# Node work of layer 1 and the output sum, done as 69 tiles inside the edge passes

### Which function is being tuned?

```python
h = maximum(_layernorm(x), 0.0)
x = x + _L0(h, node_vec1, src, dst, edge_attr_4, edge_attr_12, ...)
h = maximum(_layernorm(x), 0.0)
x = x + _L1(h, src, dst, edge_attr_64, edge_attr_4, ...)
# L0: s, v = linear(h) * z (skip);  h0, h1 = linear(h) * z
#     w = silu(edge_features @ W_fc1 / sqrt(12)) @ W_fc2 / 10
#     msg = w * h[edge_src] * edge_attr;  n = segment_sum(msg, edge_dst)
#     return c_s * skip + c_x * linear(n) * z
# L1: the same with w = edge_query @ tp_weight, a cross product more, and no z
```

### Which lines change?

The node work of layer 1 is no longer a phase. It is cut into 69 tiles of 91 nodes, and tile t is done while quad t + 3 and t + 4 of edge pass 0 run: SyncE loads both halves of the sums, VectorE adds them and makes mean and variance, ScalarE takes the square root and normalises, TensorE transposes and projects into parts of the banks that the edge sums use, ScalarE copies the rows out, SyncE stores them. The output sum is cut in the same way and done in pass 1. Both layers run in one block. The node values are written to DRAM by the first phase and read back in the layout of the new tiles (X1, z1). A test on the input says that a tile's nodes are complete when its turn comes; otherwise the general path is taken, as for the windows before.

```diff
+TR = 91
+NTILE = -(-N // TR)
+LAG = 3
+HEAD = LAG + 2
+assert LAST == 1 and TR * (NTILE - 1) < N <= TR * NTILE
...
-        table = [dram(f"table{n}", (NPAD, F)) for n in range(2)]
+        table = [dram(f"table{n}", ((NPAD, NTILE * TR)[n], F)) for n in range(2)]
+        xs = dram("xs", (NPAD, F))
+        z_flat = dram("z_flat", (NPAD,))
...
+                            sp.dma_start(xs[rows, :].rearrange("(t p) f -> p t f", p=P), x_batch(q)).then_inc(xs_out, 16)
+                    sp.dma_start(z_flat.rearrange("(t p) -> p t", p=P), z_t).then_inc(zf_out, 16)
...
-        def edge_phase(L):
+        def main_phase():
...
+            def node_projected():
+                return aps[0][0:TR, 512 - 2 * F:512]
+            def node_transposed():
+                return aps[1][0:S0, F + 32:F + 32 + TR], aps[1][0:3 * V1, F + 32 + P:F + 32 + P + TR]
...
+                            def load_sums(t):
+                                b = slot(t)
+                                wait_for(sp, e.added, 0 if b else t)
+                                src = acc[n][:, tile_rows(t), :].rearrange("h p f -> p h f")
+                                sp.dma_start(accin[:, b, :, :], src).then_inc(e.acc_last if b else e.acc_in, 16)
+                            def windows_stored(t):
+                                quads = t + 2
+                                for j in range(QUAD):
+                                    waits_alone(sp, e.sum_out[j], 16 * (quads if not isinstance(t, int) or quads < NQUAD else NQUAD if j < LAST else NQUAD - 1), 16)
+                            def store_tile(t):
+                                if n == 0:
+                                    sp.wait_ge(n_row, t + 1)
+                                    sp.dma_start(table[1][tile_rows(t), :], n_rows[:, 0:F]).then_inc(e.tile_out, 16)
+                                else:
+                                    sp.wait_ge(e.added, t + 1)
+                                    sp.dma_start(out[tile_rows(t), :], x1_tile(t)).then_inc(e.tile_out, 16)
+                            def zero_next(t):
+                                if n == 0:
+                                    sp.dma_start(acc[1][:, tile_rows(t), :].rearrange("h p f -> p h f"),
+                                                 zero[0:TR, :].unsqueeze(1).broadcast_to([TR, 2, F])).then_inc(sums_zero1, 16)
...
+                            def quad(i):
+                                if within(i - LAG, 0, NTILE):
+                                    windows_stored(i - LAG)
+                                    load_sums(i - LAG)
+                                if within(i + 1, 0, NQUAD):
+                                    load_edges(i + 1, 0)
+                                    if not isinstance(i, int) or (i + 1) * QUAD + 2 < NSUP:
+                                        load_edges(i + 1, 1)
+                                if n == 0 and within(i + 3, 0, NQUAD):
+                                    load_split(i + 3)
+                                if n == 0 and within(i + 2, 0, NQUAD):
+                                    store_split(i + 2)
+                                if within(i - 1, 0, NQUAD):
+                                    for j in range(QUAD):
+                                        store_sums(i - 1, j)
+                                if within(i - LAG, 0, NTILE):
+                                    zero_next(i - LAG)
+                                if within(i - LAG - 1, 0, NTILE):
+                                    store_tile(i - LAG - 1)
...
+                        with pool.If(is_windowed(pool)):
+                            layers[0][0]()
+                            pool.wait_ge(edges[0].tile_out, 16 * NTILE)
+                            layers[1][0]()
...
+                            def node_transposes(t, packed):
+                                waits_alone(pe, n_norm, t + 1, 1, (n_hT, t), (e.agg_done, packed))
+                                to_s, to_v = node_transposed()
+                                nc.tensor.transpose(to_s, n_hn[:, 0:S0], ident[0:TR, 0:TR])
+                                nc.tensor.transpose(to_v, n_hn[:, S0:F], ident[0:TR, 0:TR]).then_inc(n_hT_ps, 1)
+                            def node_project(t, packed):
+                                wait_for(pe, e.agg_done, packed)
+                                wait_for(pe, n_row, t)
+                                pe.wait_ge(n_hT, t + 1)
+                                o = node_projected().rearrange("p (h f) -> p h f", h=2)
+                                nc.tensor.matmul(o[:, :, 0:S0], n_hTs[:, :], ra[1][:, :].rearrange("p (h f) -> p h f", h=2), start=True, stop=True)
+                                nc.tensor.matmul(o[:, :, S0:F], n_hTv[:, :], rb[1][:, :].rearrange("p (h f) -> p h f", h=2), start=True, stop=True).then_inc(n_proj, 1)
+                            def quad(i):
+                                for j in range(QUAD):
+                                    g = QUAD * i + j
+                                    if n == 0 and within(g + 2, 0, NSUP):
+                                        hidden(i + (j + 2) // QUAD, (j + 2) % QUAD)
+                                    radial_weights(i + (j + 1) // QUAD, (j + 1) % QUAD)
+                                    if n == 0 and j in (1, 2) and within(i - LAG - 1, 0, NTILE):
+                                        (node_transposes, node_project)[j - 1](i - LAG - 1, g - 1)
+                                    aggregate(i, j)
+                                    if j == 1 and within(i - 1, 0, NQUAD):
+                                        output(i - 1)
+                                    if within(g - 1, 0, NSUP):
+                                        transposes(g - 1, (j - 1) % 2, i if j == 1 else None)
...
+                            def node_std(t):
+                                wait_for(act, n_rstd, t)
+                                act.wait_ge(n_var, t + 1)
+                                act.activation(n_sd[:, :], n_ve[:, :], ACT.Sqrt).then_inc(n_std, 1)
+                            def node_norm(t):
+                                act.wait_ge(n_shift, t + 1)
+                                wait_for(act, n_hT_ps, t)
+                                act.activation(n_hn[:, :], x1_tile(t), ACT.Relu, scale=n_rs[:, 0:1], bias=n_sh[:, 0:1]).then_inc(n_norm, 1)
+                            def node_transposed_out(t):
+                                act.wait_ge(n_hT_ps, t + 1)
+                                wait_for(act, n_proj, t)
+                                from_s, from_v = node_transposed()
+                                act.activation(n_hTs[:, :], from_s, ACT.Copy)
+                                act.activation(n_hTv[:, :], from_v, ACT.Copy).then_inc(n_hT, 1)
+                            def node_row(t):
+                                act.wait_ge(n_proj, t + 1)
+                                wait_for(act, e.tile_out, 16 * t)
+                                wait_for(act, n_skip, t)
+                                act.activation(n_rows[:, :], node_projected(), ACT.Copy).then_inc(n_row, 1)
+                            def quad(i):
+                                for j in range(QUAD):
+                                    g = QUAD * i + j
+                                    if n == 0 and within(g + 2, 0, NSUP):
+                                        silu(g + 2, j % 2)
+                                    if n == 0 and j < 2 and within(i + 2, 0, NQUAD):
+                                        (split_high, split_middle)[j](i + 2)
+                                    if n == 0 and j == 2 and within(i - LAG, 0, NTILE):
+                                        node_std(i - LAG)
+                                    if n == 0 and j == 3 and within(i - LAG, 0, NTILE):
+                                        node_norm(i - LAG)
+                                    if n == 0 and j in (1, 2) and within(i - LAG - 1, 0, NTILE):
+                                        pack(g, j % 2, lambda: (node_transposed_out, node_row)[j - 1](i - LAG - 1))
+                                    else:
+                                        pack(g, j % 2)
...
+                            def add_half(t, h):
+                                x_t = x1_tile(t)
+                                if h == 0:
+                                    wait_sums_loaded(dve, e, t)
+                                else:
+                                    dve.wait_ge(e.half_added, t + 1)
+                                if n == 0:
+                                    last = dve.scalar_tensor_tensor(out=x_t, in0=accin[:, slot(t), h, :], scalar=z1[:, bass.ds(t, 1)], in1=x_t, op0=ALU.mult, op1=ALU.add)
+                                else:
+                                    last = dve.tensor_tensor(x_t, accin[:, slot(t), h, :], x_t, ALU.add)
+                                last.then_inc(e.added if h else e.half_added, 1)
+                            def node_stats(t):
```

(130 more changed lines are left out.)

1035 lines of the change are left out of this document (566 added, 469 removed).

### What did one profiled run look like?

The page is one execution under the profiler, slowest core; times in us unless marked ns, Lnnn a source line. Parts: engine busy times, 40 slices in busy tenths (PEclk is TensorE's granted clock), DMA queues, the critical chain, the costliest instruction groups (busy, mean ns, idle before and its releaser), DMA issues. The chain is left out here.

```text
span 3651.7 us, 73093 instructions
## 1 busy us (share of the span) xinstructions
PE 2818.9 (77%) x20270; PEld 1869.5 (51%) x20270; DVE 1436.9 (39%) x4326; ACT 1246.6 (34%) x6520; POOL 1667.5 (46%) x1749
## 2 busy tenths in 40 slices
PE   8877777777777877777698878888878888788884
PEld 6644455454454555545475545544545455445442
DVE  4433333333333433334353443443444334434444
ACT  4332333323333333233242333333333333333332
POOL 3354544444444554445333444444554444444441
PEclk9977867777787777777756787777887777777876
DMA  5322222222222222222251222222222222222225
GB/s 161 93 70 59 70 64 68 64 64 63 66 68 65 76 69 68 65 62 71 74 177 56 64 61 62 61 61 61 65 63 62 61 62 61 61 61 61 63 62 155
DMA packets 226728, 264.39 MB, mean 72 GB/s; under 512 B 69464, under 2 KB 186944, under 8 KB 226566
## 3 DMA queue, kind: packets, MB, share of 16 engines
q0 software_dynamic: 85280, 156.13, 15.7%
q1 hardware_dynamic: 134854, 103.78, 9.9%
q10 hardware_dynamic: 6560, 4.10, 0.4%
HBM read 215.71 MB, written 48.09 MB: 72 GB/s over the span
## 5 line engine op out<-in xcount | busy, mean ns | idle before, releaser
L946 POOL DMA_INDIRECT G<-table,idx x1662 | 1594.4, 959 | 1720.9 <-DVE idx L1200 1218.8
L821 PE MATMUL aps<-Pr,S 128*32 128x160 f32 (+1 forms) x13296 | 1084.7, 405 | 272.8 <-issue 267.8
L821 PEld LDWEIGHTS aps<-Pr,S 128*32 128x32 f32 x13296 | 550.1, 128 | 690.5 <-issue 605.8
L1092 ACT ACTIVATE agg_sb<-aps 128x64 f32<-128x64 f32 x554 | 123.7, 223 | 1758.0 <-remote 1043.4
L810 DVE TENSOR_TENSOR Pr<-wps,G 128x384 f32<-128x384 f32 x554 | 307.2, 555 | 987.9 <-PE wps L799 412.5
L1188 DVE TENSOR_TENSOR S<-eq,meta_sb 128x384 f32<-128x384 f32 x554 | 307.9, 556 | 879.2 <-remote 727.1
L808 DVE TENSOR_TENSOR Pr<-wps,G 128x288 f32<-128x288 f32 x1385 | 549.9, 446 | 0.0
L1007 PE MATMUL tps<-ident,agg_sb 128*96 128x128 f32 (+1 forms) x554 | 197.7, 357 | 407.1 <-issue 272.7
L801 PE MATMUL wps<-tp_sb,query 64*128 64x224 f32 x1662 | 468.5, 424 | 2.8 <-issue 2.8
L799 PE MATMUL wps<-fc_sb,hid 100*128 100x192 f32 x1662 | 433.8, 410 | 10.4 <-issue 10.4
L1007 PEld LDWEIGHTS tps<-ident,agg_sb 128*96 128x96 f32 (+1 forms) x554 | 79.7, 144 | 624.6 <-issue 567.4
(11 more groups left out here) (121 smaller groups left out, 1719.2 us busy)
## 6 DMA issues: line engine op xcount, KB each, us to landing
query<-query_t SPq DMA_DIRECT2D x139, 192.0 KB
G<-table,idx POOLq DMA_INDIRECT x1662
rad<-split_d SPq DMA_DIRECT2D x417, 54.0 KB
acc<-zero POOLq DMA_DIRECT2D x40, 400.0 KB, 3.6
acc<-sums SPq DMA_DIRECT2D x554, 20.0 KB
table<-rows SPq DMA_DIRECT2D x20, 400.0 KB, 2.8
accin<-acc SPq DMA_DIRECT2D x20, 400.0 KB, 4.0
accout<-acc SPq DMA_DIRECT2D x20, 400.0 KB, 5.6
```

The source lines that it names most:

```text
L821: return nc.tensor.matmul(out_ap, s_ap, p_ap[:, cols], start=start, stop=stop, tile_position=tile)
L946: pool.indirect_dma_start(out=G[:, j, c, :], out_offset=None, in_=table[n][:, :], in_offset=bass.IndirectOffsetOnAxis(ap=idx[:, j, c:c + 1 ...
```

### How long did it take before?

| | |
|---|---|
| time, median of 3 | 2455.91 us |
| span of the profiled execution | 3651.7 us |
| mean granted TensorE clock in it | 0.775 of full |
| busy in it: PE / PEld / DVE / ACT / POOL | 2818.9 / 1869.5 / 1436.9 / 1246.6 / 1667.5 us |
| DMA moved | 264.39 MB |
| node work of layer 1, in the trace | about 1810 to 1940 us |
| output sum, in the trace | about 3609 to 3651.7 us |

### Faster or slower?

The edit cost 32.7% of the run time.

The changed kernel takes 3258.85 us (median of 4 runs, 3257.07 to 3262.29) against 2455.22 us, a ratio of 1.3273, 95% interval 1.3253 to 1.3292. It is 804 us slower, where 86 us less were forecast.

What follows compares the result with a forecast made beforehand. It took the edge passes as nearly bound by GpSimd's gathers, with added work mostly hidden: 2456 - 173 + 20 + 25 + 10 + 35 = 2373, say 2370 us, range 2300 to 2450; faster 0.83, same 0.05, slower 0.12.

Steps and rivals of the forecast that it cites:

- the edge passes are nearly bound by the gathers: Both edge passes: three gathers a step, 1662 in all at 0.96 us plus 0.30 us issue, make 2092 us of about 2158.
- work put on the other engines should mostly hide: Edge passes: node work added to engines other than GpSimd, 69 tiles in pass 0, should mostly hide beside the gathers.
- 173 us for the two stages that go: Removed: the second node stage, about 130 us in which no edge moves, and the output sum, 43 us.
- 20 us at the start: Before the first product: node values (4 MB) and 6279 single factors are read again, about 20 us added.
- 25 us between the passes: Tail between the layers: last tiles run one after another before the table can be gathered, about 25 us added.
- 10 us for the last tiles of the output: End of the kernel: the last tiles of the output sum, 10 us added.
- 35 us for the square roots: Pass 0, ScalarE: two table loads of 1.28 us a tile, mostly hidden, charged 0.5 us for each of 69 tiles.
- strongest way to the other side: Edge passes bound by TensorE's chain at lowered clock: 69 x 3.3 = 228 us, about 2565 us; slower overall given 0.12.

### Why was the prediction wrong?

**The main cause.** The cutting of the node work and the output sum into tiles made a ring. The sums of a quad (four steps, twelve gathers) are stored to DRAM, the last store has to land, both halves are loaded again, and VectorE adds them as the first thing in the next quad, ahead of the products that every later step hangs on. That path takes longer than the time to the next quad's products, so the passes run at the length of the ring: 20.1 us a quad in pass 0 and 23.3 us in pass 1, where the gathers allow 15.0. The trace shows 855 us of VectorE's waits for the load. With the two adds of pass 1 moved from the first to the last step of their quad the kernel took 2679.7 us instead of 3258.9; with those of pass 0 moved as well, and the node work behind them one quad later, 2341.2 us (the kernel with late adds below). With adds that read zeros, and so need no load, it took 2335.7 us. The loss against the kernel with late adds is 918 us, and the quads account for it: 68 x (20.1 - 15.1) = 340 us in pass 0 and 68 x (23.3 - 14.8) = 579 us in pass 1.

**What was right.** The prediction said that the edge passes are nearly bound by the gathers, at 1.26 us each, and that work put on the other engines should mostly hide. With adds that read zeros, and all the added work left in, 628 gathers ran in 800 us of pass 0, beside the node work (1.27 us each), and 399 in 500 us of pass 1 (1.25 us each). In the kernel with the late adds 1572 of the 1662 gathers began within 0.3 us of the end of the one before. It was nearly too much: TensorE was busy for 89% of the stretch in pass 0 and 94% of that in pass 1.

**The step that failed: the sum had terms for work, but none for a wait.** The prediction took off 173 us for the two stages that go and added 20 us at the start, 25 us between the passes, 10 us for the last tiles of the output and 35 us for the square roots. For waits inside the passes it had nothing: it did not say where the adds stand in VectorE's order, nor what the load in front of them waits for. In place of this nothing the runs showed 855 us of waits and 918 us of time. Where the adds stand and what the load waits for could be read beforehand. The diff lets tile t be loaded only when all but the newest quad's stores have landed, and it calls the add before the products of step 0. The trace before has the four stores of a quad at 4.44 us of issue, and the load of the sums landing 4.0 us after its issue (it was 400 KB there; the 114 KB of the changed kernel took 2.1 us). These two lines of the kernel before, from SyncE's timeline and from the view of the tile accin, were not among the rows that the prediction used:

```profile
1004.36 4.44 SPq L867 DMA_DIRECT2D acc<-sums  x4
```

```profile
DMA to landing us min/median/max: 3.0/4.0/6.2
```

The sums of a quad are ready in the middle of the next one, and the second product after them is the one behind the adds. In the kernel with late adds that product starts 6.3 us after the copy of the sums begins in pass 1 (7.3 us in pass 0), while the load is issued 10.5 us (7.2 us) after it and takes 2.1 us more: 12.6 against 6.3, and 9.3 against 7.3. The question that was missing is: what does an engine now wait for in each turn, where did that start, and is that less than a turn ago?

**The prediction's strongest way to the other side, that the passes are bound by TensorE's chain at a lowered clock and that table loads show in each quad, 2565 us: wrong in its cause and too small.** Replacing the square root by a copy, which took all but two of the table loads away, changed nothing: 3258.80 us beside 3258.85, and 2336.79 beside 2335.66 with the ring open. The clock of 0.775 belonged to the profiled execution of the kernel before; the executions that gave its time beside the experiments list 0.953 to 0.957. The clock did fall with the change, but as a result: the granted clock is 0.84 over the changed kernel and 0.98 with the adds of zeros. So the 35 us charged for the square roots were 0, though each load of a table took its 1.28 us. The Trainium skill ("ScalarE: Activation LUTs", What ACT_TABLE_LOAD costs) gives 1283 ns for the load, which the trace has to the nanosecond, and 1380 ns of drain besides. This trace has no such drain: a Silu ended at 1004.49 us, the load began at 1004.51 and the square root at 1005.81. By an estimate from that page's 2.66 us a switch, 132 switches would be 351 us; the rows give 169 us, and none of it reached the end.

**The remaining terms.** In the kernel with late adds the first product starts at 184.3 us, after a wait of 12.5 us for the node values, instead of 160.4 before: the dearer start is 24 us where I had 20 (27 us in the changed kernel, 187.6). Between the passes GpSimd waits 38.4 us for the table (39.5 us in the changed kernel), where I had 25 for the tail. From the copy of the last sums at 2332.4 us to the end at 2340.2 it is 8 us, where I had 10. With these, no charge for the square roots and the 173 us as they were, the sum is 2455 - 173 + 24 + 38 + 8 = 2352 us, and the kernel with late adds measured 2341.2. The 11 us between them stay unexplained; the 173 us were read in a stretched profile. The gain that was argued is there; the change as it was made loses it, and 804 us more, to the place of two small instructions.

**Why pass 1 lost more than pass 0.** It has no node work that could explain it. On SyncE its four stores stand behind a load of queries that waits for the edge weights of the quad's last step: sums ready at 2512.2 us, first store at 2516.0. With only this order turned round in pass 1 the kernel took 3021.1 us, 238 us less, and a quad of pass 1 took 20.1 us, as in pass 0. The landing of the stores has to be waited out as well: the Trainium skill ("DMA: Bandwidth & Descriptors", Rules for kernel authors) says that a DMA that reads what an earlier one wrote must be issued only after the first one's completion. Here that costs 1.9 us for the store and 2.1 us more for the load, in series.

### What carries over to other kernels?

When a stage is folded into a loop, draw the way from what the loop makes to where it is first used again, through every queue and landing, and put it beside the time that the loop leaves for it. A wait that is late once is late in each turn, since it moves its own source. If the way is too long, put the consumer later in its engine's order (or start from an older turn) before anything is done about the work itself, and on a queue put the store that others wait for ahead of loads with time to spare. To find such a ring, look in the trace for one wait that comes once a turn with the same length, and let the data of that one instruction come from elsewhere: the time then says at once what the ring costs.

### What did the runs show of the hardware that was not expected?

**A late load also lowers TensorE's clock.** Windows of the changed kernel over the first 9 us of one quad of pass 1 (us, busy us of PE, PEld, DVE, ACT, POOL, granted clock, DMA share, GB/s):

```profile
2501.00:2504.00 3.00, 0.00 (x0) 0.00 (x0) 2.53 (x9) 0.00 (x0) 0.00 (x0) 0.50 0.24 66
2504.00:2507.00 3.00, 2.99 (x26) 1.67 (x26) 2.11 (x7) 0.07 (x1) 1.89 (x2) 0.50 0.11 27
2507.00:2510.00 3.00, 3.00 (x32) 1.94 (x30) 2.01 (x6) 2.07 (x13) 2.26 (x3) 0.97 0.22 55
```

TensorE had been idle for 6.7 us before 2504.0, the granted clock stood at 0.50 (1.2 GHz), and the first 24 matmuls of the quad took 2.79 us against 1.50 us for the same ones at full clock (2.4 GHz). These 1.3 us lie on the ring, so the wait lengthens itself a little. This may be part of the 48 us that pass 1 gave back beyond its waits when its adds were moved (579 us of time for 531 us of waits), which was not shown apart.

**Idle time of a slowed profile is no slack.** The profiled execution of the kernel before spans 3651.7 us for a time of 2455.9, while those of the changed kernel (3255.4 for 3258.85) and of the one with late adds (2340.2 for 2341.15) span what was measured. Before, TensorE's matmuls come 0.7 us apart in one stretch of pass 0 (TensorE's timeline: start us, us, line):

```profile
1013.26 0.30 PE L821 MATMUL aps<-Pr,S 128*32 128x160 f32 x1 [0.32 <-issue]
1013.97 0.30 PE L821 MATMUL aps<-Pr,S 128*32 128x160 f32 x1 [0.41 <-issue]
1014.67 0.45 PE L821 MATMUL aps<-Pr,S 128*32 128x160 f32 x2 [0.40 <-issue]
```

That one group of 24 matmuls took about 5.5 us, where its like in the changed kernel, at full clock, takes 1.02 us. The kernel with late adds has as many matmuls in a shorter span and is not stretched, so the number of instructions alone doesn't explain it; the cause stays open. What matters for reading: the duration of a gather (959 ns on average, 957 with late adds), that of a table load (1283 ns) and the pitch of gathers that nothing held up (1.25 us) carried over, and idle times did not: ScalarE's idle time before each pack was 3.2 us there, and is 0.7 us (398.8 us / 554) with late adds.
